# Spread matrices of a graph kernel: one compare on VectorE instead of two activations on ScalarE

## The edit

A quarter's spread matrix is made by one VectorE instruction that adds `lane` to the bf16 place and compares the sum with zero, written as float32. ScalarE's two activations, the bf16 tile between them and its semaphore are gone. In VectorE's order of work the third quarter of a chunk comes first in the step, the fourth after the chunk's first product, and the first two of the next chunk after the third and fourth product.

```diff
-                def build_spread(ch, q, first):
-
-                    if q == 0:
-                        act.wait_ge(s["places_in"][ch.par], (ch.use + 1) * 16)
-                    wait(act, s["spread_made"], ch.quarters(q) - 2)
-                    a.activation(dist_s[q % 2][:, :], pl[ch.par][:, q * QT * TE:(q + 1) * QT * TE], ACT.Abs, bias=lane[:, 0:1]).then_inc(s["spread_dist"], 1)
-                    act.wait_ge(s["spread_dist"], ch.quarters(q))
-                    if not first:
-                        act.wait_ge(s["q_spread"], ch.quarters(q) - 2)
-                    a.activation(spread[q % 2][:, :, :].rearrange("p k e -> p (k e)"), dist_s[q % 2][:, :], ACT.Relu, bias=1.0, scale=-1.0).then_inc(s["spread_made"], 1)
...
                 def body(ch, prev, older, nxt):
                     first = ch is not None and not ch.before(1)
                     if first:
-                        build_spread(ch, 0, True)
-                        build_spread(ch, 1, True)
                         query_out(ch, 0, True)
                         query_out(ch, 1, True)
-                    if ch:
-                        build_spread(ch, 2, False)
                     if older:
                         build(older, 3)
                     if ch:
                         query_out(ch, 2, False)
-                        build_spread(ch, 3, False)
...
                     if prev:
                         build(prev, 0)
-                    if nxt:
-                        build_spread(nxt, 0, False)
-                        build_spread(nxt, 1, False)
...
+                def build_spread(ch, q):
+
+                    if q == 0:
+                        dve.wait_ge(s["places_in"][ch.par], (ch.use + 1) * 16)
+                    wait(dve, s["q_spread"], ch.quarters(q) - 2)
+                    v.tensor_scalar(spread[q % 2][:, :, :].rearrange("p k e -> p (k e)"), pl[ch.par][:, q * QT * TE:(q + 1) * QT * TE], lane[:, 0:1], 0.0,
+                                    ALU.add, ALU.is_equal).then_inc(s["spread_made"], 1)
+
...
+                    if ch and not ch.before(1):
+                        build_spread(ch, 0)
+                        build_spread(ch, 1)
+                    if ch:
+                        build_spread(ch, 2)
                     more = adds(older) if older else iter(())
                     parts = stats(prev, more) if prev else iter(range(6))
                     for part in range(6):
                         next(parts)
                         if ch and part < NQ:
                             product(ch, part)
+                        if ch and part == 0:
+                            build_spread(ch, 3)
+                        if nxt and part in (2, 3):
+                            build_spread(nxt, part - 2)
```

More of the change, by code:

```diff
@@ L570, in edge_semaphores @@
 def edge_semaphores(sem):
-    one = ["indexed", "onehot_dist", "onehot", "spread_dist", "spread_made", "q_spread", "q_spread_sb", "keys_t", "products",
+    one = ["indexed", "onehot_dist", "onehot", "spread_made", "q_spread", "q_spread_sb", "keys_t", "products",
            "scores", "messages",
@@ L597, in edges @@
         spread = [sb(f"spread{i}", [P, QT, TE]) for i in range(2)]
-        dist_s = [sb(f"dist_s{i}", [P, QT * TE], BF16) for i in range(2)]
         qe = [sb(f"qe{i}", [P, QT * TE]) for i in range(2)]
```

## The program it belongs to

```python
def hgt_layer(x, ntype, src, dst, etype, Wk, Wq, Wv, Wa, pri, Watt, Wmsg, skip):
    k, q, v = (typed_linear(x, ntype, W).reshape(n, H, HD) for W in (Wk, Wq, Wv))
    k_e, q_e, v_e = k[src], q[dst], v[src]
    # kw, mv: k_e and v_e times the 16x16 matrix of the edge's type and head
    a = jnp.sum(kw * q_e, axis=-1) * pri.T[etype] / SQRT_D
    ea = jnp.exp(a - segment_max(a, dst)[dst])
    attn = ea / segment_sum(ea, dst)[dst]
    msg = (mv * attn[:, :, None]).reshape(-1, H * HD)
    h = typed_linear(segment_sum(msg, dst), ntype, Wa)
    alpha = sigmoid(skip)[ntype][:, None]
    return h * alpha + x * (1.0 - alpha)
```

## Where the time went without the edit

| what | value |
|---|---|
| time, median of 3 (lowest, highest) | 4691.02 us (4690.84, 4695.14) |
| profiled execution, its span | 4688.69 us, 4686.9 us |
| TensorE busy | 3766.9 us (80%) |
| VectorE busy | 3471.1 us (74%) |
| ScalarE busy | 3153.4 us (67%) |
| GpSimd busy | 3401.6 us (73%) |
| mean granted TensorE clock | 0.917 of full speed |

### Its profile

How to read it: one execution, slowest core, us unless ns; L and a number is a source line. 1 busy time by engine, 2 the same in 40 slices (tenths; PEclk the granted TensorE clock), 3 DMA queues, 4 the chain that set the end, 5 groups by cost and what they waited for, 6 DMA issues and landing times. The chain is left out here.

```text
span 4686.9 us, 126508 instructions
## 1 busy us (share of the span) xinstructions
PE 3766.9 (80%) x28361; PEld 3408.0 (73%) x28361; DVE 3471.1 (74%) x12158; ACT 3153.4 (67%) x7273; POOL 3401.6 (73%) x3546
## 2 busy tenths in 40 slices
PE   4968878887877888778798887888887878788887
PEld 3867777777777777777676777777777777777777
DVE  3547777787777777777864777777777777777787
ACT  2456777777777777777533777777777777777774
POOL 3667777777777777777466777777777777777773
PEclk7989999999999999999898998999999999989988
DMA  6666666666666666666357666666666666666662
GB/s 178 264 208 190 198 197 196 194 191 195 196 194 190 194 196 198 197 193 191 103 191 255 182 196 194 194 190 194 197 194 193 190 193 195 193 188 195 196 196 68
DMA packets 743822, 897.53 MB, mean 191 GB/s; under 512 B 125226, under 2 KB 597918, under 8 KB 742814
## 3 DMA queue, kind: packets, MB, share of 16 engines
q1 hardware_dynamic: 586014, 464.57, 32.2%
q0 software_dynamic: 155136, 423.83, 31.9%
q10 hardware_dynamic: 1792, 0.10, 0.0%
HBM read 795.86 MB, written 92.18 MB: 189 GB/s over the span
## 5 line engine op out<-in xcount | busy, mean ns | idle before, releaser
L690 POOL DMA_INDIRECT edge_kv<-kv_table,edge_ix x3232 | 3074.5, 951 | 958.4 <-issue 886.9
L810 PE MATMUL bank<-edge_onehot,edge_msg 128*128 128x128 f32 x6464 | 956.7, 302 | 191.5 <-DVE edge_msg L885 190.7
L894 DVE TENSOR_TENSOR acc<-acc,bank 128x128 f32 x3232 | 919.1, 284 | 202.8 <-PE bank L815 61.4
L710 ACT ACTIVATE edge_dist<-ramp,edge_ix 128x128 bf16<-128x128 f32 x3232 | 1020.8, 388 | 0.0
L810 PEld LDWEIGHTS bank<-edge_onehot,edge_msg 128*128 128x128 f32 x6464 | 858.3, 211 | 220.5 <-issue 112.2
L781 PE MATMUL bank<-edge_spread,edge_qw 128*128 128x128 f32 x6464 | 922.0, 288 | 24.1 <-DMA edge_qw<-queries 22.7
L730 ACT ACTIVATE edge_qe<-bank 128x512 f32<-128x512 f32 x808 | 476.1, 589 | 663.0 <-PE bank L781 643.3
L797 PE MATMUL bank<-edge_prod,head_sum 128*128 128x128 f32 x6464 | 912.6, 292 | 0.3
L781 PEld LDWEIGHTS bank<-edge_spread,edge_qw 128*128 128x128 f32 x6464 | 834.0, 202 | 42.8 <-ACT edge_spread L724 23.6
L797 PEld LDWEIGHTS bank<-edge_prod,head_sum 128*128 128x128 f32 x6464 | 817.3, 202 | 18.1 <-DVE edge_prod L878 0.7
L789 PE MATMUL bank<-ident,edge_kv 128*128 128x128 f32 x3232 | 527.7, 288 | 269.0 <-DMA edge_kv<-kv_table,edge_ix 267.0
(11 more groups left out here) (141 smaller groups left out, 3647.7 us busy)
## 6 DMA issues: line engine op xcount, KB each, us to landing
edge_qw<-queries SPq DMA_DIRECT2D x3232, 64.0 KB
edge_pl<-places SPq DMA_DIRECT2D x202, 512.0 KB
kv_table<-tab_rows SPq DMA_DIRECT2D x100, 768.0 KB, 3.5
edge_kv<-kv_table,edge_ix POOLq DMA_INDIRECT x3232
edge_em<-edge_masks SPq DMA_DIRECT2D x202, 192.5 KB
queries<-tab_q_rows SPq DMA_DIRECT2D x50, 128.0 KB, 3.2
edge_tm<-tile_masks SPq DMA_DIRECT2D x202, 4.0 KB
ntype_i<-in_node_type SPq DMA_DIRECT2D x1, 3125.0 KB, 11.5
```

The source lines that it names most:

```text
L690: pool.indirect_dma_start(kv[ch.tri][:, j, :], None, table[:, :], bass.IndirectOffsetOnAxis(ap=ix[ch.tri][:, j:j + 1], axis=0)).then_inc(s ...
L710: last = a.activation(dist[q % 2][:, k, :], ramp[:, :], ACT.Abs, bias=rel[:, j:j + 1], scale=-1.0)
L810: last = t_.matmul(ag_ps[q % 2][:, k * TE:(k + 1) * TE], msg[:, q * QT + k, :], onehot[ch.par][:, q * QT + k, :], start=True, stop=True)
L894: v.tensor_tensor(acc[:, bass.ds(at[j], TE)], acc[:, bass.ds(at[j], TE)], ag_ps[q % 2][:, k * TE:(k + 1) * TE], ALU.add).then_inc(s["added ...
```

## On the chip

The edit cost 1.2% of the run time.

The changed kernel takes 4,746.02 us (median; 4,745.29 to 4,749.36), the kernel before 4,690.93 us beside it: 1.0118 times as long, 95% interval 1.0104 to 1.0133, or 55 us more. The profiled execution has a span of 4,747.6 us against 4,686.9 us.

What follows compares the result with a forecast made beforehand. GpSimd's back-to-back gathers were taken to bound the edge stage. The 4,691 us before plus 80 us for 808 compares made about 4,770; the forecast was 4,765 us, 4,688 to 4,890 in 8 of 10 cases.

Steps and rivals of the forecast that it cites:

- GpSimd's gathers set the pace: Edge stage: 16 back-to-back gathers in each of 202 chunks bound it, about 20 us a chunk, some 4,030 us.
- The price of a compare: Edge stage, GpSimd: each of 808 VectorE compares costs a gather 0.1 us, 80 us in all.
- one gather beside a scan: Edge stage: a gather overlapping a VectorE scan with two SBUF inputs took 1.02 in place of 0.94 us.
- estimated 0.43 to 0.48: VectorE, edge stage: length in us of one 512-element compare, estimated from a 1,664-element cast of 1,027 ns.
- every compare might block a gather for its full length: Edge stage, GpSimd: a case where each compare blocks the gather for its full 0.45 us, 364 us in all.
- The row of 1,706 ns: Start of the tables: a 128-element VectorE tensor_scalar averaged 1,706 ns beside GpSimd's work, read as the engines holding each other up.
- VectorE's room: VectorE, edge stage: 17.3 us a chunk when catching up, plus 1.8 us of compares, is 19.1, barely under 20.
- ScalarE's relief: ScalarE, off the path in the edge stage: the change takes 5.4 us a chunk off it, which alone buys nothing.

## Looking back

### Why the prediction was right, and what was off in it

**That GpSimd's gathers set the pace was right, and the main cause of the slowdown is that they got longer.** I forecast 4,765 us, from 4,688 to 4,890, and most likely slower; it was 4,746.0 us, 55 us more than before. The 3,232 gathers took 3,123.5 us instead of 3,074.5, 49.0 us more; idle time before them gave 6.8 us. They got longer where they ran into VectorE's compare. With the compare replaced by an instruction as long that reads one SBUF tensor at about 1.04 ns an element, the gathers took 3,075.3 us and the kernel 4,709.3 us, 36.7 us less. With the compares merely added to the kernel before, in which ScalarE still made the matrices, it took 4,747.85 us, as much as the change's 4,746.0.

**The price of a compare was the mis-sized term.** I put it at 0.1 us of gather time, 80 us in all, from one gather beside a scan. It is 49.0 / 808 = 0.061 us, and that the 0.1 us came this near is partly luck: it left out that most compares hit nothing, and it was less than what one costs where it hits. Of the 808 compares, 217 met a gather's start (33.0 us) and 43 its end (4.9 us), 0.146 us each. A compare lasts 0.48 us (median; estimated 0.43 to 0.48) and a gather cycle 1.25 us, but a gather can be held only at two places. One is about 0.12 us after its start: a gather held there ends about 0.82 us after the compare does. The other is about 0.83 us after its start: there it ends 0.12 us after the compare. In between it doesn't wait. The remaining 11 us of growth are beside VectorE's other two-input instructions, whose meetings moved with the schedule. That every compare might block a gather for its full length, 364 us, I had named and left out of the sum; the two places are why it didn't come.

**What kind of instruction does it was left open, and the runs narrow it down.** A compare of two SBUF tensors, 0.46 us long, stretched the gathers it met at their start to 1.084 us, almost as the compare did (1.088), and the kernel took 4,738.0 us; the one-input instruction left them at 0.946 us. Of the three, only the one-source compare also holds a gather near its end (0.969 us against 0.946). It is a fast form, 477 ns for 512 elements where the one-input maximum took 676 ns (medians), but whether its speed or its being a `tensor_scalar` does it, no run here separates. The Trainium skill, "SBUF — State Buffer", section "Who interferes with whom", has it that VectorE has a second pair of SBUF ports in common with GpSimd, that an instruction with two SBUF inputs takes the read half and one in a two-port mode both halves, and that one with a single input outside those modes takes neither. If the compare ran in such a mode, which no run here shows by itself, the traces agree with that rule in all three cases. The same section says that whoever issues first has the pair for the whole instruction and the other fully blocks; here a gather under way goes on, and it stops only at the two places, so that the mean stretch was 0.06 us and not 0.48.

**The row of 1,706 ns was a full block, averaged away.** I took it as a sign that the two engines slow each other. It is three instructions, of 278, 280 and 4,560 ns, and the third began 0.19 us after a GpSimd instruction of 4.66 us had begun:

```profile
L489 DVE TENSOR_SCALAR w_h<-w_h,tab_gate x3: 278/280/4560, 83.1 to 83.5; 128x128 f32<-128x128 f32 x3
...
83.27 9.55 POOL L443 TENSOR_SCALAR tab_part<-ntype_b,tab_rest 128x1280 f32<-128x1280 bf16 x2 [3.48 <-DVE tab_rest L487]
```

So VectorE waited there until GpSimd was through. In the edge stage it waited for a gather in the same way only where a compare began 0.47 to 0.70 us into it and ran past its end: these 104 compares took 0.62 us on average, the gathers no longer than else.

**That VectorE's room was barely enough was wrong.** I took a chunk at 17.3 us while VectorE catches up, added 1.8 us and saw 19.1 of 20. The trace of the changed kernel has 18.0 us at its shortest, so only 0.7 us of the 1.8 came on top: the 17.3 us held waits that other work can fill. With one-input instructions of 0.674 us in the compares' place, 2.7 us a chunk, VectorE was busy for 3,877.7 us, 407 us more than before, needed 18.8 us where it caught up, and the kernel took 4,711.2 us. That step didn't carry the forecast.

**A rest of 12 to 20 us stays open in the controls.** With the one-input instruction at 0.143, 0.473 and 0.674 us the kernel took 4,703.8, 4,709.3 and 4,711.2 us, never the 4,691 of before. Most of it isn't VectorE's load, as 12 us stay with the shortest. Part of it comes as waits of GpSimd of up to 3.7 us for late messages, about a turn of the loop or a multiple apart, next to VectorE's standstill on "issue" at the start of a turn. In the changed kernel the idle time before the gathers grew by only 6.8 us, so the two costs don't add up. That stretched gathers leave the messages more time would explain it, but isn't shown.

**That ScalarE's relief buys nothing was right.** It lost 985 us of busy time, and the kernel with that work kept and the compares added was no slower than the changed one beyond the spread of the runs.

### What to carry to other kernels

When GpSimd issues gathers back to back and sets the pace, the price of an instruction moved to VectorE is not VectorE's time but what its form does to the gathers. Here one SBUF input at about 1.04 ns an element left the gathers as they were (the kernel was still 12 to 20 us slower, for a reason that stays open), and two SBUF inputs or the fast one-source form cost 0.04 to 0.06 us of gather time for each 0.46 to 0.48 us instruction. Ask this before you take work off an engine that isn't on the path. The busy time of an engine and its pace when it catches up tell little about its room when part of that pace is waits that new work fills. And a mean over few instructions can hide one long wait: look at least, median and most.

### What the runs showed of the hardware

- A gather of 128 rows takes 0.946 us on GpSimd (median) and can be held by VectorE at two places, about 0.12 and 0.83 us after its start. Held at the first, it ends about 0.82 us after a compare and about 0.75 us after a scan of two SBUF tensors; held at the second, 0.12 us after the compare.
- A one-source compare that began 0.47 to 0.70 us into a gather and ran past its end was held itself, 0.62 us on average and at most 0.73 us, and ended about 0.25 us after the gather. The compare of two SBUF tensors wasn't (0.46 us).
- The 512-element compare from bf16 to float32 took 477 ns (median), a one-input maximum over 512 elements 676 ns (median).
- At a turn of a six-chunk loop VectorE stood still for 3.5 to 6.7 us on "issue" (median 4.6 us over 30 turns before), and in the controls a second standstill of 2 to 3 us came behind the first instruction in some turns.
- A loop's order of instructions moves the meetings without removing them: with three compares put ahead of the products, the stretches over 0.25 us went from 39 to 62 and the time from 4,746.0 to 4,742.2 us.
